# Mamba's state loop: half of the weighting by C on GpSimd, one ScalarE copy for B and C

### What does this kernel compute?

```python
u_t = lax.conv_general_dilated(u_t, conv_w, ...) + conv_b[None, :, None]
u = jax.nn.silu(jnp.transpose(u_t, (0, 2, 1)))
x_dbl = jnp.einsum('bld,de->ble', u, W_xproj)
dt, Bm, Cm = jnp.split(x_dbl, [DT_RANK, DT_RANK + D_STATE], axis=-1)
dt = jax.nn.softplus(jnp.einsum('blr,rd->bld', dt, W_dt) + b_dt)
A = -jnp.exp(A_log)
dA = jnp.exp(jnp.einsum('bld,dn->bldn', dt, A))
dBu = jnp.einsum('bld,bln->bldn', dt * u, Bm)
def step(hc, inp):
    dA_t, dBu_t, C_t = inp
    hc = dA_t * hc + dBu_t
    y_t = jnp.einsum('bdn,bn->bd', hc, C_t)
    return (hc, y_t)
...
y = jnp.transpose(ys, (1, 0, 2)) + u * D
y = y * jax.nn.silu(z)
out = jnp.einsum('bld,dm->blm', y, W_out)
return x + out
```

### What was edited?

ScalarE waits for both row matmuls of a state and copies B and C together (128x1024) to SBUF, for even states into the tile MT, for odd ones into KEY. The product with B on GpSimd reads that copy. The weighting by C reads it too: VectorE weights the first half only, and GpSimd the second, right after it has formed the next state's product. The row matmuls of a state come in one turn and wait for the copy of the state before, no longer for the weighting. The turn tables of all engines are new.

```diff
+        def rows_of(s, n, k):
+            both = KEY[s][:, T:3 * T] if n % 2 else MT[s][:, 0:2 * T]
+            return both[:, k * T:(k + 1) * T]
+        def formed(n):
+            return 2 * n - 1 if n else 0
+        def weighted(n):
+            return min(2 * n + 2, 2 * NM - 1)
...
 # GpSimd
-                for n in range(NM):
...
-                    pool.tensor_tensor(BIG2[s][:, 1, :], BIG1[s][:, 3, :], MT[s][:, 0:T], ALU.mult).then_inc(m_d1[s], 1)
+                for n in range(NM + 1):
+                    if n < NM:
...
+                        pool.tensor_tensor(BIG2[s][:, 1, :], BIG1[s][:, 3, :], rows_of(s, n, 0), ALU.mult)\
+                            .then_inc(m_d1[s], 1)
+                    if n:
+                        yield
                         pool.wait_ge(m_scan[s], m_scan.at(s, 4 * n - 2))
+                        if n >= 2:
+                            pool.wait_ge(m_ya[s], m_ya.at(s, 2 * n - 3))
+                        pool.tensor_tensor(BIG2[s][:, 3, :], UP[s][:, 1, PAD:PAD + T], rows_of(s, n - 1, 1), ALU.mult)\
+                            .then_inc(m_d1[s], 1)
 # ScalarE
-                    act.wait_ge(m_bc[s], m_bc.at(s, 2 * n))
-                    if n:
-                        act.wait_ge(m_d1[s], m_d1.at(s, n - 1))
-                    act.activation(MT[s][:, 0:T], bank(s, 2), ACT.Copy).then_inc(m_bs[s], 1)
+                    act.wait_ge(m_bc[s], m_bc.at(s, 2 * n + 1))
+                    if n >= 2:
+                        act.wait_ge(m_d1[s], m_d1.at(s, weighted(n - 2)))
+                        act.wait_ge(m_scan[s], m_scan.at(s, 4 * n - 5))
+                    both = KEY[s][:, T:3 * T] if n % 2 else MT[s][:, 0:2 * T]
+                    act.activation(both.rearrange("p (k n) -> p k n", k=2), PS[:, 4 * (s % NS) + 2:4 * (s % NS) + 4, :], ACT.Copy)\
+                        .then_inc(m_bs[s], 1)
 # VectorE
                         if j:
-                            dve.wait_ge(m_d1[s], m_d1.at(s, n))
+                            dve.wait_ge(m_d1[s], m_d1.at(s, weighted(n - 1) if n else formed(0)))
                         dve.tensor_tensor_scan(UP[s][:, j, PAD:PAD + T], CV[s][:, j, :], BIG2[s][:, j, :], 0.0,
                                                ALU.mult, ALU.add).then_inc(m_scan[s], 1)
                     yield
-                    dve.wait_ge(m_scan[s], m_scan.at(s, 4 * n + 2))
-                    dve.wait_ge(m_bc[s], m_bc.at(s, 2 * n + 1))
+                    dve.wait_ge(m_scan[s], m_scan.at(s, 4 * n + 1))
+                    dve.wait_ge(m_bs[s], m_bs.at(s, n))
                     if n:
-                        dve.wait_ge(m_ya[s], m_ya.at(s, 2 * n - 1))
-                    dve.tensor_tensor(BIG2[s][:, 2:4, :], UP[s][:, :, PAD:PAD + T],
-                                      bank(s, 3).unsqueeze(1).broadcast_to([P, 2, T]), ALU.mult).then_inc(m_scan[s], 1)
+                        dve.wait_ge(m_ya[s], m_ya.at(s, 2 * n - 2))
+                    dve.tensor_tensor(BIG2[s][:, 2, :], UP[s][:, 0, PAD:PAD + T], rows_of(s, n, 1), ALU.mult)\
+                        .then_inc(m_scan[s], 1)
 # TensorE
                 def sum_states(n):
-                    yield
-                    pe.wait_ge(m_scan[s], m_scan.at(s, 4 * n + 3))
                     for j in range(2):
+                        yield
+                        if j:
+                            pe.wait_ge(m_d1[s], m_d1.at(s, weighted(n)))
+                        else:
+                            pe.wait_ge(m_scan[s], m_scan.at(s, 4 * n + 3))
...
                 for n in range(NM):
+                    yield
+                    if n:
+                        pe.wait_ge(m_scan[s], m_scan.at(s, 4 * n - 4))
+                        pe.wait_ge(m_bs[s], m_bs.at(s, n - 1))
...
                     for k in range(2):
-                        yield
...
-                        elif n:
-                            pe.wait_ge(m_scan[s], m_scan.at(s, 4 * n - 1))
                         r = 16 * k + n
                         pe.matmul(bank(s, 2 + k), SM[:, r:r + 1].broadcast_to([96, P]), SPL[s][:, :],
                                   start=True, stop=True).then_inc(m_bc[s], 1)
```

More of the change, by code:

```diff
@@ L141 @@
     "pe": [
[13 rows of a table removed]
-    "act": [
[9 rows of a table removed]
-    "dve": [
[11 rows of a table removed]
[13 rows of a table added]
+    "act": [
[9 rows of a table added]
+    "dve": [
[11 rows of a table added]
     "pool": [
-        1, 1, 1, 1, 1, 1, 1, 1, 1, 1, 2, 2, 3, 1, 1, 1, 2, 1, 1, 1, 1, 1, 2, 1, 4, 1, 3, 3, 8, 8, 9, 3, 1, 8,
-        1, 5, 2, 1, 1, 17, 1, 3, 13, 4, 2, 4, 1, 2, 1, 4, 1, 2, 1, 1, 9, 1, 10, 3, 1, 1, 18, 19, 16, 16],
[3 rows of a table added]
     "sp": [
-        0, 1, 24, 35, 56, 2, 1, 1, 1, 11, 1, 4, 1, 19],
[1 row of a table added]
 }
@@ L451, in network @@
         m_scan = S("dve", 4 * NM)
-        m_d1 = S("pool", NM)
+        m_d1 = S("pool", 2 * NM)
         moe = []
@@ L724, in mamba @@
                         .then_inc(n.rs[s], 1)
-                for n in range(NM):
-                    yield
[L727 to L730, removed]
+                for n in range(NM + 1):
+                    if n < NM:
+                        yield
+                        pool.wait_ge(m_bs[s], m_bs.at(s, n))
+                        if n == 0:
+                            pool.wait_ge(m_mix[s], m_mix.at(s, 2))
+                        else:
+                            pool.wait_ge(m_scan[s], m_scan.at(s, 4 * n - 2))
+                        pool.tensor_tensor(BIG2[s][:, 1, :], BIG1[s][:, 3, :], rows_of(s, n, 0), ALU.mult)\
+                            .then_inc(m_d1[s], 1)
+                    if n:
+                        yield
                         pool.wait_ge(m_scan[s], m_scan.at(s, 4 * n - 2))
-                    pool.tensor_tensor(BIG2[s][:, 1, :], BIG1[s][:, 3, :], MT[s][:, 0:T], ALU.mult).then_inc(m_d1[s], 1)
+                        if n >= 2:
+                            pool.wait_ge(m_ya[s], m_ya.at(s, 2 * n - 3))
+                        pool.tensor_tensor(BIG2[s][:, 3, :], UP[s][:, 1, PAD:PAD + T], rows_of(s, n - 1, 1), ALU.mult)\
+                            .then_inc(m_d1[s], 1)
             def plain(layer):
@@ L1806, in mamba @@
                 for n in range(NM):
-                    for k in range(2):
[L1808 to L1814, removed]
-                        elif n:
-                            pe.wait_ge(m_scan[s], m_scan.at(s, 4 * n - 1))
+                    yield
+                    if n:
+                        pe.wait_ge(m_scan[s], m_scan.at(s, 4 * n - 4))
+                        pe.wait_ge(m_bs[s], m_bs.at(s, n - 1))
+                    else:
+                        pe.wait_ge(m_mix[s], m_mix.at(s, 0))
+                        pe.wait_ge(m_sp[s], m_sp.at(s, 1))
+                    for k in range(2):
                         r = 16 * k + n
```

### Where does the old version spend its time?

The page is one execution under the profiler, slowest core; times in us unless marked ns, Lnnn a source line. Parts: engine busy times, 40 slices in busy tenths (PEclk is TensorE's granted clock), DMA queues, the critical chain, the costliest instruction groups (busy, mean ns, idle before and its releaser), DMA issues. The chain is left out here.

```text
span 1384.6 us, 14977 instructions
## 1 busy us (share of the span) xinstructions
PE 1090.5 (79%) x4959; PEld 688.7 (50%) x4959; DVE 870.5 (63%) x1849; ACT 621.9 (45%) x1211; POOL 279.7 (20%) x258
## 2 busy tenths in 40 slices
PE   4988765765897879887768786689989989799891
PEld 2535521232663543443337562367445554699891
DVE  6667689887737666867853579761563663356442
ACT  3553375322674218655325993135233333544340
POOL 3000113214112011213040027120100004004404
PEclk9999977776998989989979998799999989999996
DMA  8100000002440000000024441055000002548992
GB/s 312 61 1 0 1 0 1 0 1 84 124 123 15 0 1 1 1 0 0 1 91 160 138 119 34 3 166 168 12 0 0 1 0 79 191 168 323 326 325 59
DMA packets 49411, 107.03 MB, mean 77 GB/s; under 512 B 4840, under 2 KB 32368, under 8 KB 48688
## 3 DMA queue, kind: packets, MB, share of 16 engines
q1 hardware_dynamic: 44656, 92.74, 20.5%
q0 software_dynamic: 4096, 8.40, 2.0%
q10 hardware_dynamic: 576, 4.87, 0.8%
HBM read 91.24 MB, written 14.75 MB: 77 GB/s over the span
## 5 line engine op out<-in xcount | busy, mean ns | idle before, releaser
L1392 DVE TENSOR_TENSOR_SCAN up<-cv,big 128x512 f32<-128x512 f32 x128 | 159.2, 1276 | 19.2 <-ACT cv L949 11.3
L1803 PE MATMUL ps<-big,consts 128*128 128x512 f32 x256 | 153.2, 733 | 8.2 <-DVE big L1399 8.2
L692 POOL TENSOR_TENSOR rstd<-ve,nhalf 128x4 f32<-128x4 f32 (+1 forms) x33 | 38.8, 1176 | 539.1 <-DVE ve L1159 447.5
L732 POOL TENSOR_TENSOR big<-big,mt 128x512 f32<-128x512 f32 x64 | 85.4, 1338 | 278.4 <-ACT mt L942 139.5
L1906 PE MATMUL ps<-big,expert_ring 128*128 128x128 f32 x904 | 119.8, 282 | 4.6 <-DVE big L1508 2.2
L1818 PE MATMUL ps<-q,row_pick 96*128 96x512 bf16 x128 | 54.4, 444 | 85.2 <-DVE big L1399 70.3
L1906 PEld LDWEIGHTS ps<-big,expert_ring 128*128 128x128 f32 x904 | 112.7, 197 | 11.1 <-issue 5.4
L1968 PE MATMUL ps<-big,weights 128*128 128x512 f32 x256 | 116.2, 595 | 0.0
L1876 PE MATMUL ps<-expert_ring,big 128*128 128x128 f32 x664 | 91.3, 281 | 9.6 <-ACT big L996 6.0
L1938 PE MATMUL ps<-qkv_parts,selectors_rounded 128*128 128x512 f32 x192 | 75.5, 507 | 23.4 <-DVE up L1546 13.9
L1876 PEld LDWEIGHTS ps<-expert_ring,big 128*128 128x128 f32 x664 | 83.3, 195 | 21.2 <-ACT big L996 13.6
(11 more groups left out here) (257 smaller groups left out, 2049.4 us busy)
## 6 DMA issues: line engine op xcount, KB each, us to landing
expert_ring<-in_e_dram SPq DMA_DIRECT2D x53, 578.0 KB, 4.1
expert_ring<-in_e_dram SPq DMA_DIRECT2D x30, 836.0 KB, 7.1
weights<-in_e_dram SPq DMA_DIRECT2D x16, 836.0 KB, 6.6
big<-slots_dram SPq DMA_DIRECT2D x21, 256.0 KB, 3.4
results_dram<-mt SPq DMA_DIRECT2D x21, 256.0 KB, 3.5
weights<-in_w_dram ACTq DMA_DIRECT2D x1, 3072.0 KB, 14.8
slots_dram<-big SPq DMA_DIRECT2D x2, 1024.0 KB, 10.3
weights<-in_w_dram SPq DMA_DIRECT2D x1, 1600.0 KB, 9.7
```

What stands on the lines that cost most here:

```text
L732: pool.tensor_tensor(BIG2[s][:, 1, :], BIG1[s][:, 3, :], MT[s][:, 0:T], ALU.mult).then_inc(m_d1[s], 1)
L1392: dve.tensor_tensor_scan(UP[s][:, j, PAD:PAD + T], CV[s][:, j, :], BIG2[s][:, j, :], 0.0, ALU.mult, ALU.add).then_inc(m_scan[s], 1)
L1803: pe.matmul(bank(s, j), ident, BIG2[s][:, 2 + j, :], start=(n == 0), stop=(n == NM - 1))\
```

### How long did it take before?

| what | value |
|---|---|
| median of 3 runs | 1383.28 us (1378.16 to 1388.27) |
| the profiled execution: time, span | 1386.5 us, 1384.6 us |
| granted TensorE clock, mean | 0.897 |
| TensorE matmul busy | 1090.5 us (79%) |
| VectorE busy | 870.5 us (63%) |
| ScalarE busy | 621.9 us (45%) |
| GpSimd busy | 279.7 us (20%) |

### What did the forecast say?

The prediction took VectorE as the bound: 56 us net lost to GpSimd against 34 us won, 22 us more VectorE time, about 17 reaching the end. 1383 + 17 = 1400 us, range 1362 to 1430 us.

### What happened to the run time?

New time over old: 1.044, so slower.

| what | before | after |
|---|---|---|
| median | 1382.78 us (10 runs) | 1443.35 us (10 runs, 1439.86 to 1449.41) |
| ratio | | 1.044, 95% interval 1.0416 to 1.0464 |
| profiled execution: time, span | 1386.5, 1384.6 us | 1439.0, 1437.2 us |
| granted TensorE clock, mean | 0.897 | 0.870 |
| VectorE busy, idle in the span | 870.5, 514.1 us | 872.2, 565.0 us |

A forecast was written before the change was run, and what follows sets the result against it.

The forecast's parts named there:

- the mechanism that it named first: In the state loop, GpSimd's products slow VectorE: about 0.6 us lost per product beside scans, assumed 0.5 us each.
- The bound: In the stretch with both streams in the state loop, VectorE bounds the kernel, busy 33.61 of 34.00 us.
- About 17 of the 22 us should reach the end: Of 22 us more VectorE time, about 17 lengthen the kernel, as VectorE isn't the limit everywhere.
- A new wait: VectorE's next second scan waits for both GpSimd products, 2.7 us or more, about as long as VectorE's own work between.
- The saving: Each of VectorE's 64 weightings by C is halved and drops by about 0.53 us: 34 us less VectorE.
- The contention: Each of GpSimd's 128 products takes 0.5 us from VectorE: 64 us, some 8 us paid already, net 56 us lost.
- On an engine with room: ScalarE's copy grows from 597 ns to an estimated 1.05 us, on an engine with room.
- said to be freed: TensorE's row matmuls no longer wait for the weighting, which frees TensorE a little.

### Why was the prediction wrong?

The forecast was 1400 us, range 1362 to 1430, more likely slower than not. The kernel took 1443 us. The direction held and so did the mechanism that it named first; the size and one whole kind of cost were missed.

**The bound.** The forecast took the loop for VectorE-bound, since VectorE was busy 33.6 of 34.0 us where both streams are in it, and counted the change in VectorE's busy time. This is the step that failed: "About 17 of the 22 us should reach the end" counts busy time alone. A new wait, that of the second scan for both of GpSimd's products, was named and then priced at nothing. After the change VectorE's total busy time was the same (870.5 and 872.2 us), and its idle time 51 us larger (514.1 to 565.0). Of these, 39 us lie before its three instructions of the loop: it waited 35.2 us for their inputs and buffers before, 73.8 us after. The second scan's wait for GpSimd rose from 6.5 to 17.3 us, the wait for ScalarE's decays (its Exp) from 11.3 to 35.1 us, and that for its copies from 7.1 to 19.6 us. VectorE remained the fullest engine in part of the loop (77.85 of 85.00 us between 260 and 345 us), but no longer in the stretch that the forecast was built on (28.97 of 34.00 us between 208 and 242 us).

**The saving.** Halving the weighting, 34 us less work for VectorE, was priced right: the instruction took 0.67 us in the median against a forecast of 0.69. But VectorE's part in the loop fell only from 280.3 to 274.5 us.

**The contention.** That GpSimd's products and VectorE's scans hold each other up was right. In the change two scans took 4.53 us when they began together with two GpSimd products of 2.36 us, and 2.34 us while GpSimd issued indirect DMAs. With one more unread product per state on GpSimd in the kernel before, the scans grew by 0.48 us a product and the kernel by 40 us. The Trainium skill, page SBUF — State Buffer, section Who interferes with whom, has the rule: a VectorE instruction with two SBUF inputs contends with a GpSimd instruction that reads SBUF, and one with at most one SBUF input, outside the 2-port performance modes, doesn't. The traces agree: the weighting that reads C from PSUM kept its 1217 ns with the added product, and took 1381 ns once C came from an SBUF copy. The term was still mis-sized: VectorE was to lose 56 us, and its instructions of the loop show 28 (with 8 us more outside the loop, whose cause isn't shown). Part of the price fell on GpSimd instead (product with B 1338 to 1448 ns in the mean, weighting 1.40 us against 1.10 undisturbed).

**The copy.** "On an engine with room" was the argument for pricing ScalarE's longer copy at nothing. The copy went from 597 to 1024 ns as forecast, but stands in the chain from state to state: made longer alone in the kernel before, it costs 8 us (ratio 1.0055). With both rows copied and C read from SBUF, in the order of before and with no work on GpSimd added, the kernel takes 1413 us, 25 us more by the ratio (1.0181, 1.0117 to 1.0245). What of the remaining 17 us is contention and what the longer path of two row matmuls ahead of the copy was not separated. Nor had ScalarE room everywhere: between 850 and 876 us of the change it is busy 25.75 of 26.00 us, nine loads of its function tables among it, and the chain of work lies on it there.

**TensorE.** The row matmuls (they spread B and C over the partitions) were said to be freed, since they no longer wait for VectorE's weighting. But they are queued behind the additions of the weighted states, which do. TensorE's groups of both, before and then after:

```profile
L1803 PE MATMUL ps<-big,consts 128*128 128x512 f32 x256 | 153.2, 733 | 8.2 <-DVE big L1399 8.2
L1818 PE MATMUL ps<-q,row_pick 96*128 96x512 bf16 x128 | 54.4, 444 | 85.2 <-DVE big L1399 70.3 <-ACT cv L936 11.3 <-DVE big L1384 3.5
```

```profile
L1830 PE MATMUL ps<-big,consts 128*128 128x512 f32 x256 | 183.2, 821 | 95.2 <-DVE big L1423 48.3 <-POOL big L752 46.4
L1843 PE MATMUL ps<-q,row_pick 96*128 96x512 bf16 x128 | 48.2, 470 | 15.9 <-ACT cv L957 13.9 <-DVE big L1408 2.1
```

The wait moved from the row matmuls to the additions, and the two together grew only from 93.4 to 111.1 us. That the wait moves comes with the row matmuls in one turn: with both rows copied and VectorE weighting in the order of before, the additions waited 77.9 us already. New in the change is a link of the chain. TensorE's second addition waits for GpSimd's weighting, GpSimd makes that behind its product of the next state, and that product needs the next state's copy. In one late stretch the chain ran through GpSimd, TensorE, ScalarE and back in 6.4 us a state, with 3.7 us of VectorE's work in it, though VectorE, held up and with the other stream's work, was nearly full there as well (37.35 of 39.00 us). Putting the second addition ahead of the next state's first half, one state later, brought the kernel to 1428 us (ratio 1.0295, 1.0232 to 1.0359) and TensorE's two waits to 91.7 us: this link costs 15 to 20 us.

TensorE also ran slower. Between 208 and 242 us its granted clock was 0.60 of full where it had been 0.80, with TensorE busy as long as before (19.50 and 19.02 us) for 29 matmuls in place of 40. Between 882 and 929 us it was 0.50, the lower of its two levels (1.2 GHz of 2.4); between 870 and 882 us TensorE had been busy 7.05 of 12.00 us. Two additions took 2.08 us at the lower clock, where before, with the clock at 0.84 (850 to 874 us), four took 3.31. Over the kernel the additions took 821 ns in the mean where they had taken 733. What the lower clock is worth in the kernel's time wasn't measured by itself.

**The order.** The forecast gave the new turn tables no price. For the work with VectorE weighting both halves from the copy, the new order takes 1435 us where the old takes 1413, 26 us more by the ratios; the link through GpSimd named above is in that figure. Part is seen in ScalarE's groups by form, before and then after:

```profile
L949 ACT ACT_TABLE_LOAD x18 | 23.1, 1283 | 0.3
L996 ACT ACT_TABLE_LOAD x15 | 19.2, 1283 | 0.3
```

```profile
L973 ACT ACT_TABLE_LOAD x21 | 26.9, 1283 | 0.4
L1020 ACT ACT_TABLE_LOAD x18 | 23.1, 1283 | 0.3
```

The two streams alternate on ScalarE between functions of different tables more often: 82 loads of 1.28 us where there were 72, 13 us more (the four groups shown hold 39 and 33 of them). All five kernels with the new tables have 82 loads, all five with the old ones 72. VectorE's scans waited 35.1 us for the decays where they had waited 11.3: 24.1 us or more with the new tables in every kernel, 18.1 us or less with the old. For the whole change, though, the tables of before (with TensorE's additions in one turn) were worse still, 1482 us. So the shares don't add up in one way only: order and product depend on each other.

**The main cause.** The saved VectorE work never reached the end: of the 34 us, VectorE lost 28 again in the loop to GpSimd's products, and the chain of a state became longer at several links, so that VectorE waited 39 us more in the loop. Taken in single steps, the loss of 61 us reads: 25 us for copying both rows and reading C from SBUF; 26 us for the new order on top of that (1.0366 less 1.0181), the link through GpSimd included; 10 us net for handing half the weighting to GpSimd. Taken the other way round, in the order of before, the same 25 us are followed by 74 us for handing half the weighting to GpSimd (1.0714 less 1.0181), of which the new order takes 38 back. Both ways share the 25 us. The other 36 are GpSimd's product and the order together, and their split depends on the way. In the change's own order the length of GpSimd's product is worth 30 us (cut to an eighth, the kernel takes 1417 us, ratio 1.0224), of which VectorE's smaller work pays back the greater part.

### What carries over to other kernels?

Before taking work from the busiest engine, follow one turn of the loop's chain through all engines: a link that gets longer on an idle engine costs as soon as the next state's first step hangs on it, and in-order queues carry the wait to work that doesn't depend on it. When a wait shrinks at one instruction, look at the one ahead of it in the queue before calling the engine freed. Moving an operand from PSUM to SBUF can cost more than the longer copy (here 25 us, of which the copy is 8), since an instruction with two SBUF inputs and GpSimd's products block each other. A new order of turns is a change of its own, with waits and ScalarE table loads to count.

### What did the runs show of the hardware?

The block between the two engines was nearly complete: one scan took 3.41 us beside 2.36 us of GpSimd products, where the next took 1.19. It can fall on either side: in the kernel after, GpSimd's product with B took 1.27 us in the median and up to 2.18 us. It isn't seen with a PSUM input: VectorE's product with B from PSUM took 658 to 693 ns over all 64 in the kernel after, also when it ran beside GpSimd's (0.69 us at 924.05 us), and a weighting from PSUM 1217 ns in the mean with one and with two GpSimd products per state. A GpSimd product of 64 columns took 0.29 us at the shortest and 0.66 us in the mean, one of 512 columns 1.08 and 1.40 us. An eighth of the columns is about a quarter of the undisturbed time, but both lose some 0.3 to 0.4 us in the mean to being held up. That limits how far cutting such a product can help.
